# One transfer for both planes of a probability chunk, and a landing place of two pieces for the adjacency

## The chip, the cores and the metric

The kernel runs on one core of a Trainium2 chip. Five engines work beside each other, each through its own queue in program order: TensorE (PE in the profile; PEld is its weight load), VectorE (DVE), ScalarE (ACT), GpSimd (POOL), and SyncE (SP), which issues the transfers here. They wait for each other by counters (semaphores). The metric is the device time of one execution in microseconds (us); less is better.

## What is computed

Two graph layers over 4096 nodes with 256 features; `adj` is a 4096 x 4096 matrix of zeros and ones in f32. The first layer is masked attention with eight heads of 64; the second averages over neighbours. Cut to what matters here:

```python
adj1 = maximum(adj, eye)
q, k, v = x @ Wqs[h], x @ Wks[h], x @ Wvs[h]                  # per head
scores = q @ k.T / 8 + 0.01 * eye - 1e16 * (1 - adj1)
att = softmax(scores, axis=-1)
x = layernorm(x + sum_h att[h] @ v[h] @ Wo[h])
h_neigh = (adj / (adj.sum(1) + 1e-5)) @ x
x = layernorm(x + relu(h_neigh @ W_neigh.T + b_neigh + x @ W_self.T + b_self))
```

## The kernel before

The rows are cut into 32 tiles of 128, and each tile goes through eight heads. The unit of the schedule is a slot: one head of one tile. A head has a row of 4096 scores per partition, in four chunks of 1024 (c = 0 to 3). Each engine's `slot(t, h)` lists by hand what it does in that slot, for up to three heads at once: VectorE masks head g+2, ScalarE exponentiates head g+1, TensorE turns and multiplies head g.

The way of one head: TensorE computes the scores (L533). VectorE adds the mask chunk `addmask` and takes the row maximum (`add_mask`, L952) into `prob`. ScalarE exponentiates in place (`exps`, L756), chunks in the order 3, 0, 2, 1. The probabilities must then be turned (keys onto partitions) and split into a high and a low f16 plane. Chunks 0 and 1 are turned by TensorE (`turn`, L553), and ScalarE and VectorE make the planes from the result (`high` L768, `low` L964). Chunks 2 and 3 (`CROSS`; i = 0 and i = 1) are split first and turned by transfers: the high plane by ScalarE for i = 0 (L763) and by POOL for i = 1 (CAST, L448), the low planes of both by POOL (L454), and then SP issues a DMA transpose of each plane into `crossT` (`cross_high` L313, `cross_low` L317), four in a slot. TensorE multiplies with the values: `values` (L564) for chunks 0 and 1, `cross_values` (L573) first for i = 1 and later in the slot for i = 0.

Where the planes lie: both high planes in the last quarter of `flank`; a low plane in place, over the first half of its own chunk of `prob`. `prob` has two buffers, so VectorE's masking of head g+2 in chunk 2 or 3 waits until the transfers of head g have read it (`crossed`, L950). A high plane is written anew each slot, behind the transfers of the head before (`crossed`, L447 and L762).

The mask of a tile is needed anew every eight slots: VectorE uses it first for head 0 of the next tile, in slot 6. The f32 adjacency rows come in four pieces of 128 x 1024, 512 KB each; POOL makes -1e16 or 0 of them (`write_mask`, L441). Pieces 1 to 3 land ahead of time in the first three quarters of `flank`. Piece 0 lands in the mask's own chunk 0, which is free only when the last head of the tile has been masked there: SP's `next_piece` waits for that in slot 5 (L304). VectorE also raises the diagonal in the chunk that holds it (L937).

SP is one queue: transposes, pieces, the next tile's queries (`next_q`, four loads each in slots 4 and 6, L280), and each tile's rows in and out share its program order. After the attention it loads the second layer's weights (L377) and rows (L385) and the first 2 MB adjacency tile (L389).

Of the kernel before, what the change touches and what calls it, by code (L numbers as in the profile page):

```python
# [6 lines left out]
CHUNK = 1024  # L7
# [14 lines left out]
def gnn_two_layers(nc, x, adj, Wks, Wqs, Wvs, Wo, W_neigh, b_neigh, W_self, b_self, out):  # L22
# [37 lines left out]
    with ExitStack() as ctx:  # L60
# [31 lines left out]
        landing = flank[:, 0:3 * CHUNK].rearrange("p (i n) -> p i n", i=3)  # L92
        high_plane = flank[:, 3 * CHUNK:N].bitcast(F16).rearrange("p (i n) -> p i n", i=len(CROSS))
        adj32 = [addmask[:, :], flank[:, :]]

        def low_plane(h, i):
            first = CROSS[i] * CHUNK
            return prob[:, h % 2, first:first + CHUNK // 2].bitcast(F16)
# [149 lines left out]
        def _(sp):  # L248
# [14 lines left out]
            def load_piece(t, c):  # L263
                to = addmask[:, 0:CHUNK] if c == 0 else landing[:, c - 1, :]
                sp.dma_start(to, adj_rows[t][:, c * CHUNK:(c + 1) * CHUNK]).then_inc(piece_loaded[c], 16)

            for c in range(NC):
                load_piece(0, c)
# [63 lines left out]
            def slot(t, h):  # L332
                g1, h1, _ = head(t, h, 1)
                g2, _, _ = head(t, h, 2)
# [12 lines left out]
                if h == 1 and more:  # L347
# [841 lines left out]
```

## Time and profile before

| | us |
|---|---|
| median of 3 runs | 2957.73 (2957.07 to 2964.36) |
| the profiled execution, its own time | 2957.38 |
| its span, first to last instruction | 2955.6 |
| TensorE busy in the span | 2862.6 (97%) |
| VectorE, ScalarE, POOL busy | 2285.8, 2288.4, 1491.1 |

The attention phase lies between some 190 and 2595 us of the span, the projections before it, the second layer behind. TensorE's granted clock is 0.997 of full speed over the span. The busy share of TensorE says that it is the engine to look at; where it stands is read from the stretches and the timeline below.

### The profile page before, as it was taken

How to read it: one execution, taken by the hardware profiler on the slowest of the kernel's cores; microseconds unless marked ns; L12 is line 12 of the kernel's file. 1: busy time of each engine (PE TensorE's matmuls, PEld its weight loads, DVE VectorE, ACT ScalarE, POOL GpSimd, SP SyncE). 2: the span in 40 equal slices, each digit the busy share in tenths (PEclk: the TensorE clock that was granted, in tenths of full speed). 3: DMA queues.
4: the chain of work that ended last, by engine and by line, in shares of the span. 5: the costliest groups of instructions: out<-in, count | busy, mean ns of one | idle time of the engine just before them, and what ended most of it. 6: DMA issues, size and time to landing. Idle time of an engine off the chain costs nothing.

```text
span 2955.6 us, 81790 instructions
## 1 busy us (share of the span) xinstructions
PE 2862.6 (97%) x27656; PEld 2094.1 (71%) x27656; DVE 2285.8 (77%) x4839; ACT 2288.4 (77%) x3970; POOL 1491.1 (50%) x904
## 2 busy tenths in 40 slices
PE   8989999999999999999999999999999999989999
PEld 4447777777777777777777777777777777745555
DVE  2358888888888888888888888888888888845555
ACT  3248888888888888888888888888888888845654
POOL 0016666666666666666666666666666666600000
PEclk9999999999999999999999999999999999999999
DMA  5628777777777777777777777777777777655674
GB/s 194 150 50 149 142 147 148 148 150 149 150 151 152 151 152 152 152 152 152 151 150 150 150 152 152 150 153 153 153 153 153 153 153 153 124 172 204 252 265 156
DMA packets 1206276, 460.88 MB, mean 156 GB/s; under 512 B 1161936, under 2 KB 1183696, under 8 KB 1200080
## 3 DMA queue, kind: packets, MB, share of 16 engines
q1 hardware_dynamic: 1206224, 460.23, 71.0%
q8 instruction: 27, 0.44, 0.1%
q14 instruction: 25, 0.20, 0.0%
HBM read 166.46 MB, written 16.78 MB: 62 GB/s over the span
## 4 chain that ended last, share of the span: by engine, by line
PE 79%; DMA 6%; SPq 6%; issue 3%; DVE 3%; POOL 2%; ACT 1%; DVEq 0%; POOLq 0%; ACTq 0%
PE banks L533 24%; PE banks L564 12%; PE banks L553 12%; PE banks L573 12%; PE banks L699 7%; DMA crossT<-prob 4%; PE banks L508 4%; SPq L280 3%; PE banks L688 2%; PE banks L590 2%; PE banks L667 2%; DMA addmask<-in_adj_dram 2%; SPq L313 2%; PE banks L517 1%; DVE probT L964 1%
## 5 line engine op out<-in xcount | busy, mean ns | idle before, releaser
L952 DVE CUSTOM_DVE_ANT_0 prob<-banks,addmask 128x1024 f32<-128x1024 f32 x1024 | 1242.0, 1219 | 235.4 <-PE banks L533 139.3
L756 ACT ACTIVATE prob<-prob,neg_max 128x1024 f32<-128x1024 f32 x1024 | 1168.3, 1152 | 19.1 <-DVE neg_max L959 19.1
L454 POOL TENSOR_TENSOR prob<-prob,flank 128x1024 f16<-128x1024 f32 x512 | 1095.7, 2143 | 138.8 <-ACT flank L763 103.1
L964 DVE TENSOR_TENSOR probT<-banks,probT 128x512 f16<-128x512 f32 x1024 | 676.4, 681 | 33.3 <-ACT probT L768 33.3
L448 POOL CAST flank<-prob 128x1024 f16<-128x1024 f32 x256 | 265.6, 1037 | 852.5 <-ACT prob L756 846.4
L564 PEld LDWEIGHTS banks<-vstack,probT 128*128 128x128 f16 x8192 | 510.7, 98 | 177.7 <-DVE probT L964 53.7
L564 PE MATMUL banks<-vstack,probT 128*128 128x128 f16 x8192 | 583.4, 219 | 49.7 <-DVE probT L964 49.5
L533 PE MATMUL banks<-kstack,q_hi 128*128 128x512 f16 x2048 | 611.2, 380 | 11.6 <-DVE chunk_max L952 5.4
L533 PE MATMUL banks<-kstack,q_lo 128*128 128x512 f16 x2048 | 610.7, 380 | 0.0
L768 ACT ACTIVATE probT<-banks 128x512 f16<-128x512 f32 x1024 | 554.9, 596 | 33.4 <-PE banks L553 1.0
L573 PEld LDWEIGHTS banks<-vstack,crossT 128*128 128x128 f16 x8192 | 498.9, 98 | 72.3 <-DMA crossT<-prob 11.4
L573 PE MATMUL banks<-vstack,crossT 128*128 128x128 f16 x8192 | 542.2, 219 | 6.2 <-DMA crossT<-prob 5.4
L553 PE MATMUL banks<-ident,prob 128*128 128x128 f32 x4096 | 533.9, 273 | 1.5 <-ACT prob L756 1.5
L553 PEld LDWEIGHTS banks<-ident,prob 128*128 128x128 f32 x4096 | 438.6, 140 | 1.9 <-ACT prob L756 1.7
L533 PEld LDWEIGHTS banks<-kstack,q_lo 128*128 128x128 f16 x2048 | 200.8, 98 | 242.9 <-issue 2.3
L774 ACT ACTIVATE row_low<-banks,inv_sum 128x64 f32<-128x64 f32 x256 | 80.4, 314 | 290.9 <-PE banks L564 290.9
L763 ACT ACTIVATE flank<-prob 128x1024 f16<-128x1024 f32 x256 | 271.5, 1061 | 5.4 <-DMA crossT<-prob 4.6
L699 PE MATMUL banks<-vstack 128*128 128x512 f16 x1024 | 241.2, 379 | 0.0
L533 PEld LDWEIGHTS banks<-kstack,q_hi 128*128 128x128 f16 x2048 | 177.2, 98 | 84.1 <-DVE chunk_max L952 16.7
L756 ACT ACTIVATION_READ_ACCUMULATOR prob<-prob,neg_max 128x1 f32 x1024 | 207.8, 203 | 0.0
L699 PEld LDWEIGHTS banks<-vstack 128*128 128x128 f16 x1024 | 95.0, 98 | 91.5
L1101 DVE COPY vstack<-banks 128x1024 f16<-128x1024 f16 x96 | 66.2, 691 | 80.6 <-PE banks L688 80.6
(81 smaller groups left out, 1643.0 us busy)
## 6 DMA issues: line engine op xcount, KB each, us to landing
flank<-in_adj_dram SPq DMA_DIRECT2D x96, 512.0 KB, 4.2
addmask<-in_adj_dram SPq DMA_DIRECT2D x16, 2048.0 KB, 7.7
flank<-in_adj_dram SPq DMA_DIRECT2D x16, 2048.0 KB, 9.5
addmask<-in_adj_dram SPq DMA_DIRECT2D x32, 512.0 KB, 4.5
q_planes<-vstack SPq DMA_DIRECT2D x8, 1024.0 KB, 5.8
q_hi<-q_planes SPq DMA_DIRECT2D x128, 64.0 KB, 2.4
q_lo<-q_planes SPq DMA_DIRECT2D x128, 64.0 KB, 2.4
kstack<-vstack SPq DMA_DIRECT2D x16, 512.0 KB, 8.2
```

Of the source, the lines that this page charges most:

```text
L448: pool.tensor_copy(high_plane[:, 1, :], prob[:, h % 2, 3 * CHUNK:N]).then_inc(plane_high_ready[1], 1)
L454: pool.tensor_tensor(low_plane(h, i), prob[:, h % 2, first:first + CHUNK], high_plane[:, i, :], ALU.subtract).then_inc(plane_low_ready[i], 1)
L533: mm = pe.matmul(score_ps[c % 2][:, b, :], q[:, h, :], kstack[:, h, c * CHUNK + b * SUB:c * CHUNK + (b + 1) * SUB], start=(part == 0), sto ...
L553: mm = pe.transpose(bank_of(s)[:, b * P:(b + 1) * P], prob[:, h % 2, m * P:(m + 1) * P], ident[:, :])
L564: mm = pe.matmul(av_ps, probT[:, s % NPT, b, part, :], vstack[:, h, s * BS + b, :], start=(s == 0 and b == 0 and part == 0), stop=(s == 2 ...
L573: mm = pe.matmul(av_ps, crossT[:, i, part, b, :], vstack[:, h, CROSS[i] * CB + b, :], start=False, stop=False)
L699: mm = pe.matmul(banks[:, 4 + i, :], adjT[i][:, m * P:(m + 1) * P], gsplit[:, m].rearrange("p s d -> p (s d)"), start=(m == 0), stop=(m == ...
L756: act.activation(cols, cols, ACT.Exp, bias=neg_max[:, h % 2:h % 2 + 1], accum_out=chunk_sum[:, h % 2, c:c + 1]).then_inc(exp_ready, 1)
L763: act.activation(high_plane[:, 0, :], prob[:, h % 2, 2 * CHUNK:3 * CHUNK], ACT.Copy).then_inc(plane_high_ready[0], 1)
L768: act.activation(probT[:, s % NPT, :, 0, :], bank_of(s).rearrange("p (b q) -> p b q", b=BS), ACT.Copy).then_inc(hi_ready, 1)
L952: dve.tensor_tensor_reduce(prob[:, h % 2, cols], score_ps[c % 2].rearrange("p b n -> p (b n)"), addmask[:, cols], 1.0, LOWEST, ALU.add, AL ...
L964: dve.tensor_tensor(probT[:, s % NPT, :, 1, :], bank_of(s).rearrange("p (b q) -> p b q", b=BS), probT[:, s % NPT, :, 0, :], ALU.subtract). ...
```

## The change

`flank` is divided anew: two places of 1024 for landing pieces instead of three, and in the second half the two planes of a chunk side by side (`planes[:, i, 0]` high, `planes[:, i, 1]` low), for both chunks. The low planes leave `prob`. One DMA transpose of 128 x 2048 turns both planes of a chunk (`cross`), issued when the low plane is written. Pieces land in place c % 2: pieces 0 and 1 a tile ahead, pieces 2 and 3 in slot 5, each when the mask piece before it in its place has been read. POOL writes masks 0 and 1 in slot 5 between its two low planes, and masks 2 and 3 in slot 6 between its CAST and the low planes. VectorE's wait before it overwrites chunks 2 and 3 is for the low plane's write. Waits that counted 32 per head count 16.

```diff
-        landing = flank[:, 0:3 * CHUNK].rearrange("p (i n) -> p i n", i=3)
-        high_plane = flank[:, 3 * CHUNK:N].bitcast(F16).rearrange("p (i n) -> p i n", i=len(CROSS))
+        landing = flank[:, 0:2 * CHUNK].rearrange("p (i n) -> p i n", i=2)
+        planes = flank[:, 2 * CHUNK:N].bitcast(F16).rearrange("p (i s n) -> p i s n", i=len(CROSS), s=2)
...
             def load_piece(t, c):
-                to = addmask[:, 0:CHUNK] if c == 0 else landing[:, c - 1, :]
-                sp.dma_start(to, adj_rows[t][:, c * CHUNK:(c + 1) * CHUNK]).then_inc(piece_loaded[c], 16)
+                sp.dma_start(landing[:, c % 2, :], adj_rows[t][:, c * CHUNK:(c + 1) * CHUNK]).then_inc(piece_loaded[c], 16)
             for c in range(NC):
+                if c >= 2:
+                    sp.wait_ge(mask_ready, c - 1)
                 load_piece(0, c)
...
             def next_piece(t, c):
-                if c == 0:
-                    wait_apart(sp, masked_ready, (t * H - 1) * NC + 1)
-                else:
-                    wait_apart(sp, mask_ready, (t - 1) * NC + c + 1)
+                wait_apart(sp, mask_ready, t * NC + c - 1)
                 load_piece(t, c)
-            def cross_high(g, i):
-                wait_apart(sp, plane_high_ready[i], g + 1)
+            def cross(g, i):
+                wait_apart(sp, plane_low_ready[i], g + 1)
                 if later(g, 1):
                     wait_apart(sp, av_done, (g - 1) * NAV + (2 if i == 1 else 4))
-                sp.dma_start_transpose(crossT[:, i, 0], high_plane[:, i, :]).then_inc(crossed[i], 16)
-            def cross_low(g, h, i):
-                wait_apart(sp, plane_low_ready[i], g + 1)
-                sp.dma_start_transpose(crossT[:, i, 1], low_plane(h, i)).then_inc(crossed[i], 16)
+                sp.dma_start_transpose(crossT[:, i].rearrange("p s b q -> p (s b) q"),
+                                       planes[:, i].rearrange("p s n -> p (s n)")).then_inc(crossed[i], 16)
...
             def slot(t, h):                                   # SP
+                if live(g1):
+                    cross(g1, 1)
                 if h == 5 and more:
-                    next_piece(t + 1, 0)
+                    next_piece(t + 1, 2)
+                    next_piece(t + 1, 3)
                 if live(g1):
-                    cross_low(g1, h1, 1)
-                    cross_high(g1, 0)
-                    cross_low(g1, h1, 0)
+                    cross(g1, 0)
                 if h == 7 and in_tiles and (not isinstance(t, int) or t + 2 < T):
-                    next_piece(t + 2, 1)
+                    next_piece(t + 2, 0)
                 if h == 0 and more:
-                    next_piece(t + 1, 2)
-                if h == 1 and more:
-                    next_piece(t + 1, 3)
+                    next_piece(t + 1, 1)
...
-                if live(g2):
-                    cross_high(g2, 1)
...
             def slot(t, h):                                   # POOL
                 if live(g1):
                     plane_high(g1, h1)
                 if h == 6 and more:
+                    write_mask(t + 1, 2)
                     write_mask(t + 1, 3)
                 if live(g1):
                     plane_low(g1, h1, 1)
-                    plane_low(g1, h1, 0)
                 if h == 5 and more:
                     write_mask(t + 1, 0)
                     write_mask(t + 1, 1)
-                    write_mask(t + 1, 2)
+                if live(g1):
+                    plane_low(g1, h1, 0)
...
                 if c in CROSS and later(g, 2):                # VectorE, add_mask
-                    wait_apart(dve, crossed[CROSS.index(c)], 32 * (g - 1))
+                    wait_apart(dve, plane_low_ready[CROSS.index(c)], g - 1)
```

On SP, slot 5 of the loop over tiles, before: the piece from `in_adj_dram`, then the low plane of chunk 3, the high and the low plane of chunk 2, and last the high plane of chunk 3 of the head after. L243 is `wait_apart`.

```order
L265 REGISTER_ALU [waits masked_ready]
L265 DMA addmask<-in_adj_dram 128x1024
L317 DMA_TRANSPOSE crossT<-prob 128x8x128 [waits plane_low_ready_1]
L243 REGISTER_ALU [waits plane_high_ready_0]
L313 DMA_TRANSPOSE crossT<-flank 128x8x128 [waits av_done]
L317 DMA_TRANSPOSE crossT<-prob 128x8x128 [waits plane_low_ready_0]
L243 REGISTER_ALU
L243 ISA [waits plane_high_ready_1]
L313 DMA_TRANSPOSE crossT<-flank 128x8x128 [waits av_done]
```

The same slot on SP now, where L239 is `wait_apart`:

```order
L239 ISA [waits plane_low_ready_1]
L308 DMA_TRANSPOSE crossT<-flank 128x16x128 [waits av_done]
L239 REGISTER_ALU
L260 ISA [waits mask_ready]
L260 DMA flank<-in_adj_dram 128x1024
L239 REGISTER_ALU
L260 ISA [waits mask_ready]
L260 DMA flank<-in_adj_dram 128x1024
L239 REGISTER_ALU [waits plane_low_ready_0]
L308 DMA_TRANSPOSE crossT<-flank 128x16x128 [waits av_done]
```

Two pieces now stand between the transposes of the two chunks, where one piece stood ahead of both low planes.

On POOL, the end of slot 5 and slot 6, before: both low planes of slot 5, masks 0, 1 and 2, and in slot 6 the CAST, mask 3 and the low planes.

```order
L454 TENSOR_TENSOR prob<-prob,flank 128x1024 [waits plane_high_ready_1]
L454 TENSOR_TENSOR prob<-prob,flank 128x1024 [waits plane_high_ready_0]
L243 ISA
L441 TENSOR_SCALAR addmask<-addmask 128x1024 [waits piece_loaded_0]
L243 ISA [waits piece_loaded_1]
L441 TENSOR_SCALAR addmask<-flank 128x1024 [waits masked_ready]
L243 REGISTER_ALU [waits piece_loaded_2]
L441 TENSOR_SCALAR addmask<-flank 128x1024 [waits masked_ready]
L243 ISA
L243 REGISTER_ALU [waits exp_ready]
L448 CAST flank<-prob 128x1024 [waits crossed_1]
L243 REGISTER_ALU [waits piece_loaded_3]
```

The same stretch on POOL now, down to the wait for piece 2 in slot 6:

```order
L441 TENSOR_TENSOR flank<-prob,flank 128x1024 [waits plane_high_ready_1]
L239 ISA
L239 ISA [waits piece_loaded_0]
L428 TENSOR_SCALAR addmask<-flank 128x1024 [waits masked_ready]
L239 REGISTER_ALU [waits piece_loaded_1]
L428 TENSOR_SCALAR addmask<-flank 128x1024 [waits masked_ready]
L441 TENSOR_TENSOR flank<-prob,flank 128x1024 [waits plane_high_ready_0]
L239 ISA
L239 REGISTER_ALU [waits exp_ready]
L435 CAST flank<-prob 128x1024 [waits crossed_1]
L239 REGISTER_ALU [waits piece_loaded_2]
L428 TENSOR_SCALAR addmask<-flank 128x1024 [waits masked_ready]
```

Masks 0 and 1 moved ahead of the low plane of chunk 2, and mask 2 moved behind the CAST of slot 6.

## Rows read from the trace of the kernel before

**Rows 1.** Slots, POOL's CAST to CAST: length, busy of PE, PEld, DVE, ACT, POOL.

```profile
1440.09:1448.87 8.78, 8.78 (x98) 6.87 (x97) 7.71 (x17) 7.82 (x15) 5.32 (x3) 1.00 0.67 135
1411.57:1422.52 10.95, 10.95 (x110) 8.81 (x109) 8.30 (x19) 8.42 (x16) 5.31 (x3) 1.00 0.85 174
```

**Rows 2.** Mask piece 0 (L441): count, min/median/max ns, first to last start, whole run, then 190:490.

```profile
L441 POOL TENSOR_SCALAR addmask<-addmask x32: 1046/1047/1063, 25.5 to 2508.8; 128x1024 f32<-128x1024 f32 x32
...
L441 POOL TENSOR_SCALAR addmask<-addmask x3: 1046/1046/1046, 263.1 to 417.5; 128x1024 f32<-128x1024 f32 x3
```

**Rows 3.** Waits over the whole run: waiter, awaited, us in total, times, longest.

```profile
POOL addmask L441 <- DMA addmask<-in_adj_dram: 105.1, 32, 23.3
...
PE banks L564 <- DVE probT L964: 49.5, 34, 2.6
```

**Rows 4.** Timeline of a seam: start, length, engine, line, operation, idle before.

```profile
1457.66 1.04 POOL L448 CAST flank<-prob 128x1024 f16<-128x1024 f32 x1 [3.07 <-ACT prob L756]
...
1457.99 1.06 PE L573 MATMUL banks<-vstack,crossT 128*128 128x128 f16 x16
...
1458.84 2.14 POOL L454 TENSOR_TENSOR prob<-prob,flank 128x1024 f16<-128x1024 f32 x1
...
1460.03 1.06 ACT L763 ACTIVATE flank<-prob 128x1024 f16<-128x1024 f32 x1
...
1460.19 1.06 PE L573 MATMUL banks<-vstack,crossT 128*128 128x128 f16 x16
...
1460.84 1.21 DVE L952 CUSTOM_DVE_ANT_0 prob<-banks,addmask 128x1024 f32<-128x1024 f32 x1
...
1461.23 2.14 POOL L454 TENSOR_TENSOR prob<-prob,flank 128x1024 f16<-128x1024 f32 x1 [0.25 <-ACT flank L763]
...
1465.86 1.05 POOL L441 TENSOR_SCALAR addmask<-addmask 128x1024 f32<-128x1024 f32 x1 [2.48 <-DMA addmask<-in_adj_dram]
...
1467.28 1.23 DVE L952 CUSTOM_DVE_ANT_0 prob<-banks,addmask 128x1024 f32<-128x1024 f32 x1 [2.48 <-PE banks L553]
```

**Rows 5.** SP's own timeline around the same seam, issues alone.

```profile
1443.57 1.23 SPq L317 DMA_TRANSPOSE crossT<-prob  x1
1445.01 1.23 SPq L313 DMA_TRANSPOSE crossT<-flank  x1
...
1456.58 1.39 SPq L280 DMA_DIRECT2D q_hi<-q_planes  x2
1458.16 1.29 SPq L280 DMA_DIRECT2D q_lo<-q_planes  x2
1459.76 1.26 SPq L313 DMA_TRANSPOSE crossT<-flank  x1
1461.37 0.36 SPq L265 DMA_DIRECT2D addmask<-in_adj_dram  x1
```

**Rows 6.** Bytes moved, 40 slices each, of 1441:1446, 1462:1466 and 1466:1470.

```profile
GB/s 0 0 0 0 0 0 0 0 0 0 0 0 0 12 158 225 225 215 211 211 213 201 188 185 54 0 0 0 0 8 143 223 227 219 207 211 197 221 170 162
...
GB/s 179 192 100 103 164 0 82 41 164 246 246 246 287 205 164 164 123 164 328 287 287 287 246 246 241 310 374 346 261 182 223 149 123 143 102 197 287 287 289 270
...
GB/s 287 289 289 289 189 133 294 292 289 274 254 241 248 238 195 212 210 197 220 223 161 195 52 0 0 0 0 0 0 0 0 0 0 0 0 0 0 0 0 0
```

**Rows 7.** DMA issues of the run: count, KB each, median us to landing.

```profile
flank<-in_adj_dram SPq DMA_DIRECT2D x96, 512.0 KB, 4.2
addmask<-in_adj_dram SPq DMA_DIRECT2D x16, 2048.0 KB, 7.7
...
crossT<-prob SPq DMA_TRANSPOSE x512, 3.2
```

**Rows 8.** Chain that ended last, at this seam and behind the last head.

```profile
1461.83 4.98 DMA crossT<-prob
...
2589.38 1.28 SPq L317
...
2602.61 13.34 DMA addmask<-in_adj_dram
```

More of the change, by code:

```diff
@@ L332, in slot @@
             def slot(t, h):
-                g1, h1, _ = head(t, h, 1)
-                g2, _, _ = head(t, h, 2)
+                g1, _, _ = head(t, h, 1)
                 in_tiles = later(t, 0)
                 more = in_tiles and (not isinstance(t, int) or t + 1 < T)
+                if live(g1):
+                    cross(g1, 1)
                 if h == 5 and more:
-                    next_piece(t + 1, 0)
+                    next_piece(t + 1, 2)
+                    next_piece(t + 1, 3)
                 if live(g1):
-                    cross_low(g1, h1, 1)
-                    cross_high(g1, 0)
-                    cross_low(g1, h1, 0)
+                    cross(g1, 0)
                 if h == 7 and in_tiles and (not isinstance(t, int) or t + 2 < T):
-                    next_piece(t + 2, 1)
+                    next_piece(t + 2, 0)
                 if h == 0 and more:
-                    next_piece(t + 1, 2)
-                if h == 1 and more:
-                    next_piece(t + 1, 3)
+                    next_piece(t + 1, 1)
                 if h == 2 and later(t, 1):
@@ L356, in slot @@
                     next_q(t, 1)
-                if live(g2):
-                    cross_high(g2, 1)
-            next_piece(1, 1)
-            for h in (H - 2, H - 1):
-                slot(-1, h)
+            next_piece(1, 0)
+            slot(-1, H - 1)
             for h in range(H):
@@ L391, in _ @@
             for i in range(2):
-                sp.wait_ge(crossed[i], 32 * T * H)
+                sp.wait_ge(crossed[i], 16 * T * H)
             sp.dma_start(adj32[1], adj_rows[1]).then_inc(adj1_loaded[1], 16)
@@ L437, in write_mask @@
                 wait_apart(pool, piece_loaded[c], 16 * t + 16)
-                if later(t, 1) and c > 0:
+                if later(t, 1):
                     wait_apart(pool, masked_ready, (t * H - 1) * NC + c + 1)
                 cols = slice(c * CHUNK, (c + 1) * CHUNK)
-                pool.tensor_scalar(addmask[:, cols], addmask[:, cols] if c == 0 else landing[:, c - 1, :],
+                pool.tensor_scalar(addmask[:, cols], landing[:, c % 2, :],
                                    -1.0, MASK_VAL, ALU.add, ALU.mult).then_inc(mask_ready, 1)
@@ L446, in plane_high @@
                 if later(g, 1):
-                    wait_apart(pool, crossed[1], 32 * g)
-                pool.tensor_copy(high_plane[:, 1, :], prob[:, h % 2, 3 * CHUNK:N]
+                    wait_apart(pool, crossed[1], 16 * g)
+                pool.tensor_copy(planes[:, 1, 0, :], prob[:, h % 2, 3 * CHUNK:N]
                                  ).then_inc(plane_high_ready[1], 1)
@@ L453, in plane_low @@
                 first = CROSS[i] * CHUNK
-                pool.tensor_tensor(low_plane(h, i), prob[:, h % 2, first:first + CHUNK], high_plane[:, i, :],
+                pool.tensor_tensor(planes[:, i, 1, :], prob[:, h % 2, first:first + CHUNK], planes[:, i, 0, :],
                                    ALU.subtract).then_inc(plane_low_ready[i], 1)
@@ L569, in cross_values @@
             def cross_values(g, h, i):
-                pe.wait_ge(crossed[i], 32 * (g + 1))
+                pe.wait_ge(crossed[i], 16 * (g + 1))
                 for b in range(CB):
@@ L761, in plane_high @@
                 if later(g, 1):
-                    act.wait_ge(crossed[0], 32 * g)
-                act.activation(high_plane[:, 0, :], prob[:, h % 2, 2 * CHUNK:3 * CHUNK], ACT.Copy
+                    act.wait_ge(crossed[0], 16 * g)
+                act.activation(planes[:, 0, 0, :], prob[:, h % 2, 2 * CHUNK:3 * CHUNK], ACT.Copy
                                ).then_inc(plane_high_ready[0], 1)
```

5 lines of the change are left out of this document (1 added, 4 removed).

## The prediction

> **What bounds the kernel now.** I read the views in this order: the table of stretches, the mask writes of one line, the waits, the timeline of one tile's seam, SP's own timeline, and the flow of bytes under it. In the attention phase the unit is one head, a slot. An ordinary slot takes 8.78 us, and TensorE works through all of it; the slot that carries the previous tile's output projection takes 10.95 us, again without a gap [rows 1]. So a tile of eight heads costs 7 x 8.78 + 10.95 = 72.41 us of TensorE's own work. Yet mask piece 0 is written at 263.1 us for the second tile and at 2508.8 us for the 32nd [rows 2], 30 periods of 74.86 us. The 2.45 us between the two figures are the seam between tiles: 31 seams, some 76 us, 2.6% of the time. Nothing else can be won in this phase without less TensorE work, and that the change leaves as it is.
>
> The seam's timeline [rows 4] shows the mechanism. In slot 5 of a tile (POOL's CAST at 1457.66) mask piece 0 is fetched straight into the mask's own place, so SP can ask for it only after the last head has used the old one, and in its program order it does so at 1461.37 [rows 5]. POOL can write the mask at 1465.86, after waiting 2.48 us; and VectorE, which does masking and low planes in one queue, stands 2.48 us before 1467.28 (the row names TensorE's turn as releaser, but mask 0 is what ended last, at 1465.86 + 1.05). Summed over the run POOL waits 105.1 us for these 32 pieces, and TensorE 49.5 us for VectorE's low planes [rows 3].
>
> **What goes.** Pieces 0 and 1 now wait in the two landing buffers a tile ahead, so POOL writes mask 0 right behind low plane 1: 1458.84 + 2.14 = 1460.98, so masks 0 and 1 stand by 1463.0 (two times 1.05, one behind the other), well ahead of 1467.28. The 2.45 us of each seam lose their cause, 31 x 2.45 = 76 us. VectorE's wait for a transpose before it overwrites a chunk becomes a wait for POOL, which comes earlier; in an ordinary slot it holds TensorE up by nothing [rows 1], so it gains nothing.
>
> **The merged transfer in an ordinary slot.** One plane's transpose takes SP 1.23 us to issue, and the next follows 0.21 us later (1443.57 + 1.23 to 1445.01, [rows 5]); it lands 3.2 us after its start [rows 7], and the first strip shows why [rows 6]: of the issue at 1441.56 (slices of 0.125 us) bytes move from 1442.7 to 1444.05, at about 210 GB/s, which is 256 KB in 1.24 us, the issue time itself. So the issue sets the pace, and the bytes end 1.24 us and the landing 2.0 us after the issue ends. No row shows a transpose of 512 KB. I take issue 2 x 1.23 = 2.47 us and landing 2.47 + 2.0 = 4.45 us; bounds: 3.2 us (the second half free) and 6.4 us (two whole landings, which would be the third rival below at its worst, 31 x 8 x 1.4 = 350 us more). Now the offsets from POOL's CAST, read in slot 5 [rows 4]: low plane 1 ends at +3.32, low plane 0 at +5.71. SP issues pair 1 at +3.4 and, when its issue is over, pair 0 at 3.4 + 2.47 + 0.21 = +6.1; they land at +7.9 and +10.55. Their users come one slot later: TensorE at 1457.99 and 1460.19, hence +9.1 and +11.3; POOL's next CAST at +8.8 and ScalarE's next high plane (1460.03) at +11.15, since both now overwrite a plane that the merged transfer reads. The slack left is 0.6 us at the least, so the ordinary slot stays at 8.78 us: a gain and a cost of 0. Against it stands the Trainium skill, "DMA: Bandwidth & Descriptors", section Rules for kernel authors, which tells one to issue a DMA early and wait late: holding the high plane back gives that up, and if the rule decided here, the time would be that of the third rival below. No row of before shows it deciding. Half as many issues on SP are worth nothing by themselves, as SP is only waited for through a transfer.
>
> **The seam after the change.** SP's program in slot 5 now reads: pair 1 of head 6, piece 2, piece 3, pair 0 of head 6. The q loads ahead of it don't delay it: in slot 4 pair 0's issue ends at 1457.66 - 8.78 + 6.1 + 2.47 = 1457.45, the four q loads took 2.87 us (1456.58 to 1458.16 + 1.29, [rows 5]), which with gaps gives 1460.6, before low plane 1 is ready. So:
> pair 1 issued 1461.06 to 1463.53, its bytes done at 1464.8, landed 1465.5, in time for 1457.99 + 8.78 = 1466.77.
> Piece 2 issued at 1463.87 (a load follows a transpose's issue by 0.35 us: 1459.76 + 1.26 to 1461.37), first bytes 1.1 us later as in the first strip, so 1464.97; piece 3 is issued at about 1464.5.
> Pair 0: low plane 0 comes behind masks 0 and 1 and ends near 1465.15, so SP issues it at 1465.25, but its bytes queue behind 1 MB of loads. How long these hold the queue: of the load issued at 1461.37 the first bytes come at 1462.5 (second strip, slices of 0.1 us), and the entries from there add up to its 512 KB near 1464.85 [rows 6], 2.35 us; a 2 MB load lands in 7.7 us where a 512 KB one takes 4.2 [rows 7], so each further 512 KB adds 1.17 us. Two pieces: 2.35 + 1.17 = 3.5 us, until 1468.5. Then the pair itself: the plane behind the load in before was issued at 1461.83 and landed 4.98 us later at 1466.81 [rows 8], its bytes done 0.75 us earlier (as 1444.05 stands to 1441.56 + 3.2), at 1466.05, so 1.2 us for it; the next plane, already queued, flowed at 289 GB/s (third strip, [rows 6]), 0.9 us. So 2.1 us, done at 1470.6, landed at 1471.35.
> TensorE wants pair 0 at 1460.19 + 8.78 = 1468.97 and stands 2.4 us. Nothing hides that: its queue is in order, and the fourth score block and the last values stand behind. Meanwhile masks 2 and 3 wait for their pieces (landed 1468.05 and 1469.2) and are ready at 1469.1 and 1470.3; VectorE asks for mask 2 a slot after 1460.84, at 1469.6, so this is covered by half a us, and mask 3 by TensorE's stall. Pair 1 of head 7 starts behind mask 3, near 1472.5, lands at 1477 and is wanted at 1466.77 + 8.78 + 2.4 = 1477.95; covered by 0.9 us. ScalarE's high plane 0 of head 7 waits until 1471.35 as well; the chunk that it exponentiates behind it is turned by TensorE only in slot 7, after the stall.
>
> **The ends.** The last pair 0 occupies SP to 2591.8 instead of 2589.38 + 1.28 = 2590.66, and the loads of the second layer, which are on the chain that ended last up to the load at 2602.61 [rows 8], move with it: +1.1 us. The first pair lands up to 4.45 - 3.2 = 1.25 us later than the first planes did, of which I take 0.8. SP's two new waits in the first loads are for masks written from 25.5 us on [rows 2], long before anything behind them is wanted: 0.
>
> **The sum.** The profiled execution took 2957.38 us, a span of 2955.6 and 1.8 around it, 0.35 below the median. The seam: 31 x (2.4 - 2.45) = -1.5. The ends: +1.9. Together 2957.4 + 0.4, about **2958 us**: one wait is replaced by another of the same size.
>
> **The rivals.**
> First, the seam is mostly cleared. The least that 1 MB can hold the queue is 2 x 1.17 = 2.35 us and the pair's least is 2 x 0.9 us: bytes done at 1469.1, landed 1469.9, stall 0.9 us. 31 x (0.9 - 2.45) = -48, so 2911 us. For it: the rest of a 2 MB load and queued planes do reach these rates. Against: a load alone never did, and piece 2 starts alone.
> Second, the seam grows. If the two loads don't overlap (2 x 2.35) and both planes take 1.2 us, the pair lands at 1472.8 and TensorE stands 3.85 us: 31 x 1.4 + 1.9 = +45, 3003 us.
> Third, slower everywhere: the plane buffer becomes a loop. ScalarE's high plane 0 (1.06 us), POOL's start (0.15) and low plane (2.14), SP's turn (0.4) and the merged landing L must fit 8.78 us, since the next high plane overwrites what the transfer reads: 3.75 + L. It decides from L = 5.0 us. If the bytes moved only once all is issued, L = 2.47 + 2.47 + 0.75 = 5.7, the slot costs 0.7 us more, 31 tiles of 8 cost 174 us: 3130 us. For it: the slack of 0.6 us is thin. Against: bytes move 1.1 us after an issue's start, before its 1.23 us are over [rows 5, 6].
>
> **How the numbers follow.** Forecast (stall 1.9 to 2.9 us, 2942 to 2974): 0.55. First rival, from 2942 down to 2911: 0.20. Second, from 2974 up to 3003: 0.13. Third: 0.12. Of the forecast 0.09 lie below 2949 and 0.09 above 2967; 0.3% is about what a measurement of this kernel can tell from no change. So faster 0.29, same 0.37, slower 0.34. The range leaves out the third rival and the ends of the other two: 2920 to 2998.
>
> **What would show it.** In the changed profile: POOL's masks 0 and 1 directly behind low plane 1, without a wait for a piece; TensorE's cross values (now L561) waiting some 2.4 us for a transpose once per tile; POOL waiting about 0.6 us for piece 2; a transpose's issue near 2.47 us and its landing near 4.45; ordinary slots of 8.78. The forecast is wrong if ordinary slots are longer, if the transpose overtakes the loads, or if the cross values wait under 2 or over 3 us.

## The result and the profile after

The changed kernel takes 3036.23 us (median of 4 runs, 3026.76 to 3051.31) against 2957.40 us before: 1.0266 of the time, 95% interval 1.0219 to 1.0312. The forecast was 2958 us in a range of 2920 to 2998, so the change costs 79 us where it was expected to cost nothing, and the time lies outside the range. The profiled execution is the longest of the four: 3051.3 us, a span of 3049.5, mean granted clock 0.980 (0.984 to 0.988 in the others; 0.997 in the span of before).

The first part of the page gives busy time and count of instructions, the sixth the landing of a transfer:

```profile
PE 2900.7 (95%) x27656; PEld 2128.0 (70%) x27656; DVE 2292.9 (75%) x4839; ACT 2288.2 (75%) x3970; POOL 1489.4 (49%) x904
...
crossT<-flank SPq DMA_TRANSPOSE x512, 4.5
```

TensorE issues the same 27656 matmuls as before, yet is busy for 2900.7 us instead of 2862.6. That is the first thing to see: 38.1 us are the same work done more slowly. Its idle time grew from 2955.6 - 2862.6 = 93.0 to 3049.5 - 2900.7 = 148.8 us, by 55.8. The two make up the 93.9 us between the profiled executions. So there are two causes to find.

The waits of the whole run say where TensorE is idle (waiter, awaited, us in total, times, longest):

```profile
ACT flank L751 <- DMA crossT<-flank: 118.5, 37, 4.3
PE banks L561 <- DMA crossT<-flank: 114.1, 39, 4.1
POOL addmask L428 <- DMA flank<-in_adj_dram: 89.2, 59, 23.0
```

VectorE's low planes, for which TensorE waited 49.5 us before [rows 3], are gone from the head of the list. In their place the cross values wait 114.1 us for a transpose, and ScalarE's high plane 0 waits for the same one. The slots, POOL's CAST to CAST as in [rows 1] (length, busy of PE, PEld, DVE, ACT, POOL, then granted clock):

```profile
1412.18:1420.96 8.78, 8.78 (x98) 6.87 (x97) 7.71 (x17) 7.82 (x15) 5.31 (x3) 1.00 0.70 137
1429.75:1444.13 14.38, 10.61 (x98) 8.07 (x97) 8.19 (x18) 7.94 (x15) 7.31 (x6) 0.88 0.79 156
1444.13:1452.91 8.78, 8.78 (x98) 6.87 (x97) 7.63 (x17) 7.82 (x15) 5.32 (x3) 1.00 0.65 128
```

An ordinary slot is still 8.78 us. All of the loss is in slot 6 of each tile: 5.6 us, at a granted clock of 0.88. The seam of that tile, first on POOL (to be laid beside [rows 4]):

```profile
1420.96 1.04 POOL L435 CAST flank<-prob 128x1024 f16<-128x1024 f32 x1 [3.08 <-ACT prob L744]
1422.14 2.13 POOL L441 TENSOR_TENSOR flank<-prob,flank 128x1024 f16<-128x1024 f32 x1
1424.24 2.06 POOL L428 TENSOR_SCALAR addmask<-flank 128x1024 f32<-128x1024 f32 x2
1426.26 2.14 POOL L441 TENSOR_TENSOR flank<-prob,flank 128x1024 f16<-128x1024 f32 x1
1429.75 1.04 POOL L435 CAST flank<-prob 128x1024 f16<-128x1024 f32 x1 [1.34 <-ACT prob L744]
1432.00 1.04 POOL L428 TENSOR_SCALAR addmask<-flank 128x1024 f32<-128x1024 f32 x1 [1.21 <-DMA flank<-in_adj_dram]
1434.43 1.04 POOL L428 TENSOR_SCALAR addmask<-flank 128x1024 f32<-128x1024 f32 x1 [1.39 <-DMA flank<-in_adj_dram]
```

On SP's queue (issues alone, as [rows 5]):

```profile
1424.49 2.03 SPq L308 DMA_TRANSPOSE crossT<-flank  x1
1426.86 1.43 SPq L260 DMA_DIRECT2D flank<-in_adj_dram  x2
1428.60 13.77 SPq L308 DMA_TRANSPOSE crossT<-flank  x3
```

And on TensorE:

```profile
1431.85 0.59 PE L521 MATMUL banks<-kstack,q_lo 128*128 128x512 f16 x2
1436.22 1.07 PE L561 MATMUL banks<-vstack,crossT 128*128 128x128 f16 x16 [3.77 <-DMA crossT<-flank]
...
1438.46 1.91 PE L552 MATMUL banks<-vstack,probT 128*128 128x128 f16 x16
```

Masks 0 and 1 follow low plane 1 without a wait: the old seam is gone. But pair 0, issued at 1428.60 behind the two pieces, lands at 1436.2, and TensorE stands 3.77 us. Behind the stall the sixteen value matmuls of L552 take 1.91 us; in an ordinary slot they take 1.06. The chain that ended last names the same link in tile after tile (start, length):

```profile
1428.60 7.58 DMA crossT<-flank
...
1585.23 7.53 DMA crossT<-flank
...
1664.03 7.90 DMA crossT<-flank
...
1742.39 6.39 DMA crossT<-flank
```

### The profile page after: what moved, and what is told of

It reads as the page before. It is cut to its first block, busy times and chain, and to the rows that moved or that the text cites. A ratio compares the mean times of both kernels' runs of the same rounds, so it can differ in the third digit from the quotient of the medians.

```text
span 3049.5 us, 80559 instructions
## 1 busy us (share of the span) xinstructions
PE 2900.7 (95%) x27656; PEld 2128.0 (70%) x27656; DVE 2292.9 (75%) x4839; ACT 2288.2 (75%) x3970; POOL 1489.4 (49%) x904
## 4 chain that ended last, share of the span: by engine, by line
PE 80%; DMA 10%; POOL 4%; DVE 3%; issue 2%; SPq 1%; ACT 1%; POOLq 0%; DVEq 0%; ACTq 0%
PE banks L521 24%; PE banks L552 12%; PE banks L561 12%; PE banks L541 12%; DMA crossT<-flank 8%; PE banks L687 7%; PE banks L496 4%; POOL flank L441 3%; PE banks L676 2%; PE banks L578 2%; PE banks L655 2%; PE banks L505 1%; POOL addmask L428 1%; DVE prob L940 1%; DVE probT L952 1%
## 5 line engine op out<-in xcount | busy, mean ns | idle before, releaser
L441 POOL TENSOR_TENSOR flank<-prob,flank 128x1024 f16<-128x1024 f32 x512 | 1093.3, 2138 | 135.6 <-ACT flank L751 99.7
L561 PE MATMUL banks<-vstack,crossT 128*128 128x128 f16 x8192 | 551.5, 221 | 114.1 <-DMA crossT<-flank 114.1
L561 PEld LDWEIGHTS banks<-vstack,crossT 128*128 128x128 f16 x8192 | 505.5, 99 | 184.5 <-DMA crossT<-flank 133.5
L521 PE MATMUL banks<-kstack,q_hi 128*128 128x512 f16 x2048 | 618.7, 384 | 6.5 <-DMA wreg<-in_L_gnn_Wo_dram 5.1
L552 PEld LDWEIGHTS banks<-vstack,probT 128*128 128x128 f16 x8192 | 530.5, 100 | 130.3 <-issue 14.9
L521 PE MATMUL banks<-kstack,q_lo 128*128 128x512 f16 x2048 | 621.2, 385 | 0.0
L552 PE MATMUL banks<-vstack,probT 128*128 128x128 f16 x8192 | 601.3, 223 | 1.9 <-DVE probT L952 1.9
L428 POOL TENSOR_SCALAR addmask<-flank 128x1024 f32<-128x1024 f32 x128 | 132.7, 1045 | 98.1 <-DMA flank<-in_adj_dram 89.2
```

The costliest lines, as they stand in the source:

```text
L441: pool.tensor_tensor(planes[:, i, 1, :], prob[:, h % 2, first:first + CHUNK], planes[:, i, 0, :], ALU.subtract).then_inc(plane_low_ready[i ...
L521: mm = pe.matmul(score_ps[c % 2][:, b, :], q[:, h, :], kstack[:, h, c * CHUNK + b * SUB:c * CHUNK + (b + 1) * SUB], start=(part == 0), sto ...
L552: mm = pe.matmul(av_ps, probT[:, s % NPT, b, part, :], vstack[:, h, s * BS + b, :], start=(s == 0 and b == 0 and part == 0), stop=(s == 2 ...
L561: mm = pe.matmul(av_ps, crossT[:, i, part, b, :], vstack[:, h, CROSS[i] * CB + b, :], start=False, stop=False)
```

## The experiments

Theory A: pair 0 queues behind 1 MB of loads, and a stall that long costs granted clock on top. Rival B: the merged transfer by itself is the cause. Rival C: it is POOL's order, masks 0 and 1 ahead of low plane 0. After the first eight runs Theory D and Rival E came in for one question that was left.

### How many loads stand in the queue

In `e1` both pieces of slot 5 are left out, as below; in `e2` only piece 3:

```diff
                 if h == 5 and more:                # SP, slot(t, h)
-                    next_piece(t + 1, 2)
-                    next_piece(t + 1, 3)
```

> The changed kernel without the two loads of slot 5: pieces 2 and 3 are not fetched after the first tile, and masks 2 and 3 are made of the pieces 0 and 1 that lie there, so a quarter of a tile's adjacency is used twice and the rest left out. Merged transposes, POOL's order and all waits on TensorE stay. Theory A (pair 0 queues behind 1 MB of loads; the stall of 3.8 us then costs clock): without the loads pair 0 lands 4.5 us after low plane 0, some 0.7 us late, no drop of the granted clock, 2957 - 31 x (2.45 - 0.7) + 2 = about 2905 us. Rival B (the merged transfer itself, landing 4.5 instead of 3.2 us and holding both planes, is what costs): about 3030 us as in the changed kernel. Rival C (POOL's masks 0 and 1 ahead of low plane 0 are what costs): a stall of 2 us or more remains, 2945 us or more.

> The changed kernel with one of the two loads of slot 5: piece 3 is not fetched after the first tile, mask 3 is made of piece 1 once more, so an eighth of the mask's input is wrong and half the late bytes are left out. Theory A: the stall lies between that of no load (0.7 us) and of two (3.8 us); by my sum for one load (2.35 us of queue, 2.1 us for the pair) about 1.5 us; 2930 us, clock hardly lower. Rivals B and C: within 20 us of the run without late loads if that is slow, thus above 2945 us.

Measured: 2921.40 us with no load (ratio to before 0.9873, 0.9852 to 0.9895) and 2957.15 with one (0.9996, 0.9987 to 1.0006); with two it is 3036.23. The waits at the cross values, of `e1` and of `e2`:

```profile
PE banks L558 <- DMA crossT<-flank: 24.5, 43, 1.9
```

```profile
PE banks L560 <- DMA crossT<-flank: 59.6, 66, 2.2
```

The loads are what counts: 24.5, 59.6 and 114.1 us of waiting for none, one and two. The first costs 36 us of time and the second 79, and in `e1` and `e2` the granted clock stays at 0.996 to 0.999. Both came out above what Theory A gave, by 16 and 27 us, so something else is lost too, 0.5 and 0.9 us per tile.

### The loads behind the pair

```diff
                 if live(g1):                       # SP, slot(t, h)
                     cross(g1, 1)
+                    cross(g1, 0)
                 if h == 5 and more:
                     next_piece(t + 1, 2)
                     next_piece(t + 1, 3)
-                if live(g1):
-                    cross(g1, 0)
```

> The changed kernel with SP's order in slot 5 turned: pair 1, pair 0, then pieces 2 and 3. Theory A: pair 0 of head 6 is late by only some 0.7 us, but the pieces land 3 us later, so POOL, which keeps masks 2 and 3 ahead of its low planes, makes low plane 1 of head 7 some 4 us later, and TensorE stands about 5 us for that pair in slot 7: the stall moves by a slot and grows, 3050 to 3110 us. Rival C (POOL's order alone): no slower than the changed kernel, 3030 us. A gain would say that the order on SP was all there was to it: about 2905 us.

Measured: 3114.90 us, ratio 1.0532 (1.0497 to 1.0567), a little above the upper end. In the tile shown TensorE stands 3.09 us for the pair of head 7 and 1.34 us for VectorE before it, where Theory A had some 5 us at the pair alone. POOL at that seam:

```profile
1397.59 1.05 POOL L428 TENSOR_SCALAR addmask<-flank 128x1024 f32<-128x1024 f32 x1 [5.00 <-DMA flank<-in_adj_dram]
1398.85 1.05 POOL L428 TENSOR_SCALAR addmask<-flank 128x1024 f32<-128x1024 f32 x1 [0.21 <-DMA flank<-in_adj_dram]
```

Its SP issued the two pieces at 1392.67, with no transpose behind them in the queue:

```profile
1392.67 1.40 SPq L260 DMA_DIRECT2D flank<-in_adj_dram  x2
```

So this run also measures two pieces that nothing follows. Over all 31 seams, from the issue of piece 2 to the start of a mask, the medians are 4.96 us (mask 2) and 6.26 us (mask 3). In the changed kernel, where pair 0 is queued behind the pieces, they are 5.59 and 7.52. So the pieces come later with a transfer queued behind them. How much later is not the same in every run, as `e9` shows below.

### POOL's order, without the loads

```diff
                 if live(g1):                       # POOL, slot(t, h), in the kernel of e1
                     plane_low(g1, h1, 1)
+                    plane_low(g1, h1, 0)
                 if h == 5 and more:
                     write_mask(t + 1, 0)
                     write_mask(t + 1, 1)
-                if live(g1):
-                    plane_low(g1, h1, 0)
```

> The kernel without the loads of pieces 2 and 3 (masks 2 and 3 are made from the old content of the landing places, so the adjacency is partly wrong), and in slot 5 POOL writes low plane 0 ahead of masks 0 and 1 instead of behind them. It measures what is left beside the loads. Theory A: POOL's order costs only the 0.5 us per tile that TensorE still waited without the loads, 15 us, perhaps up to 1 us per tile with what follows in the next slots: 2890 to 2908 us. Rival C (masks 0 and 1 ahead of low plane 0 are a main part of the loss): 2881 us or less, the time before without its seams. Rival B (the merged transfers cost something in every slot): no change, 2915 to 2923 us.

Measured: 2922.27 us (0.9875, 0.9856 to 0.9894), no change. Rival C falls, and with it the guess that the order costs half a microsecond per tile. Rival B gave this number, but not for its reason, since the ordinary slots of `e1` and `e8` are 8.78 us like all others. The seam of `e8` still costs 1.0 us per tile (its slot takes 10.00 us in the median, the one behind it 8.55). It shows at POOL's CAST of slot 7:

```profile
1371.30 2.06 POOL L425 TENSOR_SCALAR addmask<-flank 128x1024 f32<-128x1024 f32 x2
1373.33 4.27 POOL L438 TENSOR_TENSOR flank<-prob,flank 128x1024 f16<-128x1024 f32 x2
1380.27 1.04 POOL L432 CAST flank<-prob 128x1024 f16<-128x1024 f32 x1 [2.66 <-DMA crossT<-flank]
```

Masks 2 and 3 of slot 6 push both low planes back by 2 us, and the CAST then waits for the merged pair made from the first. That this wait is the whole of what remains was not tried.

### The merge, undone whole and by halves

`e5` keeps the landing place of two pieces and POOL's order, with a transfer for each plane as before:

```diff
-                    cross(g1, 1)                   # SP, slot(t, h)
+                    cross_low(g1, h1, 1)
                 if h == 5 and more:
                     next_piece(t + 1, 2)
                     next_piece(t + 1, 3)
-                    cross(g1, 0)
+                    cross_high(g1, 0)
+                    cross_low(g1, h1, 0)
...
+                if live(g2):
+                    cross_high(g2, 1)
```

> The change without its first half: the landing place of two pieces and POOL's order as in the changed kernel (masks 0 and 1 ahead of low plane 0, pieces 2 and 3 between the transposes of the two chunks in slot 5), but each plane turned by a transfer of its own and the low planes back in prob, as before. Theory A (the transposes of chunk 2 stand behind 1 MB of loads in SP's queue, TensorE waits for them, and a stall that long costs granted clock as well): nearly as slow as the changed kernel, 2990 to 3045 us, TensorE waiting 3 to 4 us per tile at the cross values of chunk 2, mean granted clock under 0.992. Rival B (the merged transfer itself makes the stall): at most 2960 us, TensorE waiting under 1.5 us per tile. If two transposes are slower behind loads than one, it comes out above 3045.

Measured: 2962.86 us (1.0014, 1.0002 to 1.0025), clock 0.993 to 0.996. A seam of TensorE:

```profile
1395.68 1.07 PE L572 MATMUL banks<-vstack,crossT 128*128 128x128 f16 x16 [1.88 <-DMA crossT<-prob]
```

Theory A's number was missed by 27 us at least: the landing place alone takes the old seam away and puts one that costs as much in its place (a stall of 1.80 us in the median), and the merge makes the other 73 us. Neither theory had that; Rival B, with at most 2960 us and a wait under 1.5, came nearer, but `e1` has the merge too and lost nothing like it: the merge costs this where the loads stand beside it. Two further kernels ask which merge: chunk 3's, which stands ahead of the pieces, or chunk 2's, which stands behind them. `e9` splits chunk 3 alone, and its high plane is turned early:

```diff
-                    cross(g1, 1)                   # SP, slot(t, h)
+                    cross_plane(g1, 1, 1)          # low plane
...
+                if live(g2):
+                    cross_plane(g2, 1, 0)          # high plane of the next head
```

> The changed kernel with the transfer of chunk 3 alone split again: its high plane is turned as soon as POOL's CAST has written it, ahead of the loads of pieces 2 and 3, and only its low plane (256 KB) is left right before them. Chunk 2 keeps the merged transfer behind the loads. It asks which of the two merged transfers costs the 73 us between the kernel with two transposes (2963) and the changed one (3036). Theory D (what counts is how many bytes stand in the queue at the seam: 256 KB less ahead of the loads, so that loads and pair 0 start 1.2 to 1.5 us earlier): TensorE waits 2.0 to 2.5 us per tile instead of 3.8, the granted clock stays at 0.99 or more, 2955 to 2985 us. Rival E (a merged transfer behind loads is slow in itself): 3020 to 3040 us.

`e10` splits chunk 2 alone; both of its planes stay behind the pieces:

```diff
-                    cross(g1, 0)                   # SP, slot(t, h)
+                    cross_plane(g1, 0, 0)
+                    cross_plane(g1, 0, 1)
```

> The changed kernel with the transfer of chunk 2 alone split again: its high plane and its low plane are turned one behind the other, both behind the loads of pieces 2 and 3. Chunk 3 keeps the merged transfer ahead of them. Theory D (the bytes in the queue at the seam count, and these are the same): TensorE still waits 3.4 to 3.9 us per tile, 3015 to 3045 us. Rival E (a merged transfer behind loads is slow in itself): TensorE waits about 1.9 us, 2950 to 2975 us.

Measured: 2972.45 us for `e9` (1.0038, 1.0022 to 1.0055; clock 0.992 to 0.993) and 3017.95 for `e10` (1.0191, 1.0163 to 1.0219; clock 0.985 to 0.988). A seam of TensorE in each, `e9` first:

```profile
1324.58 1.07 PE L571 MATMUL banks<-vstack,crossT 128*128 128x128 f16 x16 [2.41 <-DMA crossT<-flank]
```

```profile
1343.25 1.89 PE L568 MATMUL banks<-vstack,crossT 128*128 128x128 f16 x16 [2.91 <-DMA crossT<-flank]
```

Both are as Theory D had them in time. Taking 256 KB out of the way ahead of the pieces is worth some 64 us, splitting the transfer behind them some 18 (the kernel before stood 4 us higher beside these two runs than beside the changed kernel). The stalls of `e10`, 2.92 us in the median, are shorter than D's 3.4 to 3.9, so a little of Rival E stays: in `e10` mask 3 follows mask 2 by 1.31 us (median of the seams in which mask 2 waits for its piece), in the changed kernel by 1.82, in `e3` by 1.23. But it is not the large transpose behind the pieces alone: `e9` has the same one there, and its mask 3 follows by 1.30, and comes 6.26 us after the issue of piece 2, as in `e3`. The pieces were slowest where both neighbours were large. Nor do the bytes ahead explain all of D's gain: in `e9` the transfer ahead lands 1.54 us after the issue of piece 2 instead of 2.12, and from there mask 3 still comes sooner, after 4.74 us instead of 5.44. Why was not settled.

### The granted clock

`e6` shortens the stall, by putting the last score block ahead of the cross values:

```diff
-                if live(g):                        # TensorE, slot(t, h)
-                    cross_values(g, h, 0)
                 if live(g2):
                     scores(g2, h2, t2, 3)
                 if live(g):
+                    cross_values(g, h, 0)
                     values(g, h, 3)
```

> The changed kernel with TensorE's last score block of a slot (0.87 us of matmuls) put ahead of the cross values of chunk 2 in every slot, so that at the seam this work lies under the wait. Theory A: the wait at the cross values shrinks from 3.8 to about 2.9 us, which is 31 x 0.87 = 27 us, and since a shorter wait leaves the granted clock higher, more than that comes back: 2965 to 3000 us, mean granted clock 0.985 to 0.997. If only the wait counts and the clock stays where it was (0.98 to 0.988): 3005 to 3015 us. If the score block that is asked for earlier waits for VectorE instead: 3025 us or more.

`e7` leaves the transfer as late as it is and lets TensorE work while it waits, by computing score block 2 of slot 6 four times:

```diff
-                    scores(g2, h2, t2, 2)          # TensorE, slot(t, h)
+                    scores(g2, h2, t2, 2, repeats=4 if h == 6 else 1)
```

> The changed kernel, but in slot 6 of each tile TensorE computes score block 2 four times over into the same place before it hands it on: 12 more matmuls, 2.6 us, ahead of the cross values of chunk 2 and so within the 3.8 us of the wait. The transfer they wait for is untouched. If the granted clock is lost because TensorE stands idle (Theory A), the wait left is some 1.2 us, the granted clock is 0.995 or more and the time falls although more is computed: 2985 to 3000 us (the changed kernel's span times its clock, 2988 us, is what the wait alone makes). If the clock has nothing to do with the idle time: 3020 to 3045 us, clock 0.98 to 0.988. If the extra matmuls don't fit under the wait: above 3045 us.

Measured: `e7` 3004.71 us (1.0147, 1.0127 to 1.0167), clock 0.998 in all four runs. It issues 384 matmuls more than the changed kernel (28040), some 83 us at 0.87 us for four, and is 31.5 us faster. Its seam slot, and the wait in it:

```profile
1335.15:1347.63 12.48, 11.55 (x111) 7.97 (x109) 8.10 (x18) 7.95 (x15) 7.33 (x5) 1.00 0.76 162
```

```profile
1341.48 1.07 PE L562 MATMUL banks<-vstack,crossT 128*128 128x128 f16 x16 [0.93 <-DMA crossT<-flank]
```

The transfer ends nearly as late as ever and the clock is 1.00. So of the 79 us, 47.5 (3004.7 - 2957.2) are the wait, and 31.5 came back with the clock. Some 4 of these 31.5 are the transfer's: over the 31 seams TensorE resumes 14.86 us after the CAST of slot 5 in `e7`, 15.00 in the changed kernel (means). The seam of the changed kernel cut into the work before the stall, the stall, and the work behind it, and below them the seam slot of another tile (columns as above, clock third from the end):

```profile
1426.15:1432.45 6.30, 6.30 (x63) 4.60 (x60) 5.50 (x14) 5.75 (x11) 3.74 (x4) 1.00 0.98 222
1432.45:1436.22 3.77, 0.00 (x0) 0.00 (x0) 2.08 (x4) 0.02 (x1) 2.38 (x3) 1.00 0.95 162
1436.22:1440.17 3.95, 3.95 (x37) 3.12 (x37) 1.25 (x3) 2.17 (x3) 3.44 (x2) 0.66 0.33 63
...
1739.94:1751.49 11.55, 8.96 (x99) 6.79 (x97) 8.10 (x18) 7.94 (x14) 8.76 (x7) 1.00 0.76 174
```

After 3.77 us of idleness the granted clock is 0.66 over the next 3.95 us; a 2 us stretch within them, 1438 to 1440, stands at 0.50, the 1.2 GHz level. In the other tile TensorE stood for 2.59 us, and the slot has 1.00 throughout. But the length of the stall does not decide alone. Here is a seam of the same run that kept its clock, the wait and then the 4 us behind it:

```profile
1282.42 1.07 PE L561 MATMUL banks<-vstack,crossT 128*128 128x128 f16 x16 [3.75 <-DMA crossT<-flank]
```

```profile
1282.40:1286.40 4.00, 3.98 (x49) 3.50 (x50) 1.63 (x5) 3.18 (x6) 3.48 (x2) 1.00 0.33 63
```

Over the 31 seams the clock fell at 24, with stalls of 2.91 to 4.10 us, and kept 1.00 at 7, with stalls of 2.50 to 3.75. What tells the two apart was not tried. The Trainium skill, "TensorE: Matmul & The Clock Gate", section HAM oscillation — how this bites in real kernels, describes a loop whose wait for a DMA makes the next piece of work start at the low clock, in every round. The trace agrees, with 0.66 behind the stall shown, but not in every round: the fall came at 24 of the 31 seams, and here the measurement decides.

`e6` came to 3020.28 us (1.0205, 1.0185 to 1.0225), in none of its three brackets (it lies between the second and the third), clock 0.988 to 0.990. An ordinary slot of it:

```profile
1313.54:1322.45 8.91, 8.91 (x98) 6.79 (x97) 7.71 (x17) 7.83 (x15) 5.31 (x4) 1.00 0.67 131
```

The new order makes five slots of a tile 0.13 us longer, 31 x 5 x 0.13 = 20 us (the slot with the output projection stays at 10.95, the one behind the seam is no longer), and the kernel is still 16 us faster than the changed one. So the seams gave back about 36 us where the moved work alone is 27. The difference is smaller than the spread of the changed kernel's own runs, so `e6` does not show the clock's share; `e7` does.

### A version that is faster than both

Before, with three landing places that the pieces share in turn: pieces 0 to 2 wait a tile ahead, and only piece 3 is loaded in slot 5, behind the transposes of head 6, which stay four. POOL writes masks 0 to 2 behind both low planes, and mask 3 in slot 6 between them.

```diff
-                to = addmask[:, 0:CHUNK] if c == 0 else landing[:, c - 1, :]
-                sp.dma_start(to, adj_rows[t][:, c * CHUNK:(c + 1) * CHUNK]).then_inc(piece_loaded[c], 16)
+                sp.dma_start(landing[:, c % 3, :], adj_rows[t][:, c * CHUNK:(c + 1) * CHUNK]).then_inc(piece_loaded[c], 16)
...
-                if h == 5 and more:                # SP, slot(t, h)
-                    next_piece(t + 1, 0)
                 if live(g1):
                     cross_low(g1, h1, 1)
                     cross_high(g1, 0)
                     cross_low(g1, h1, 0)
+                if h == 5 and more:
+                    next_piece(t + 1, 3)
```

> The kernel before with another late piece: separate transposes as before, three landing places, pieces 0 to 2 a tile ahead, and piece 3 fetched into place 0 in slot 5, when mask 0 has been written and behind the transposes of head 6; POOL writes masks 0 to 2 at the end of slot 5, and mask 3 in slot 6 between its low planes. Nothing is left out. Theory A: no transfer wanted in slot 6 stands behind a load, and no mask waits for one (mask 3 is ready near 1470.8 and wanted at 1471.1 in the time of the kernel before), so the seam falls from 2.45 us to at most 0.5: 2885 to 2900 us, faster than both. If late loads cost through the flow of bytes wherever they stand, the seam stays at 1.5 us or more: 2925 us or more.

Measured: 2910.64 us (2909.51 to 2912.56), ratio 0.9834 (0.9813 to 0.9855). That is 47 us below before and 11 above the upper end of what was expected. The last slots of a tile now run through in the eight tiles with the diagonal in chunk 2, as here:

```profile
1440.85:1449.63 8.78, 8.78 (x98) 6.87 (x97) 7.84 (x18) 7.82 (x15) 6.33 (x4) 1.00 0.82 170
1449.63:1458.42 8.79, 8.79 (x99) 6.88 (x97) 7.65 (x17) 7.83 (x15) 5.33 (x4) 1.00 0.75 148
```

What is left stands in eight tiles whose seam slot takes 10.54 to 10.56 us, those with the diagonal in chunk 1, and in the last eight, with 9.98 to 10.38; the first seven have some 9.0. `e11` tried to mend the eight by writing masks 0 and 1 between the low planes:

```diff
+                if h == 5 and more:                # POOL, slot(t, h)
+                    write_mask(t + 1, 0)
+                    write_mask(t + 1, 1)
                 if live(g1):
                     plane_low(g1, h1, 0)
                 if h == 5 and more:
-                    write_mask(t + 1, 0)
-                    write_mask(t + 1, 1)
                     write_mask(t + 1, 2)
```

> The kernel with three landing places and separate transposes that beat both (2910.6 us), with masks 0 and 1 of slot 5 written between POOL's two low planes, as the changed kernel does it, instead of behind both. There the seam still costs 1.8 us in the tiles whose diagonal lies in chunk 1 (VectorE asks for mask 1, raises its diagonal, and only then adds it). If the earlier masks 0 and 1 are what is missing: 8 x 1.8 us less, about 2896 us. If the low plane of chunk 2, which now comes 2.06 us later, becomes late for ScalarE and TensorE instead (it has about 2 us of slack): 2908 to 2925 us.

Measured: 2936.97 us (0.9925, 0.9903 to 0.9948), 26 us worse than `e4` and slower than either line of the expectation. The eight tiles still take 10.55 us each, and nearly all others became slower. By the waits it was neither ScalarE nor TensorE that became late by the transposes, but POOL by piece 3, whose load stands behind the delayed low plane 0 in SP's queue; no run tried this by itself. POOL's wait for its pieces in `e4`, then in `e11`:

```profile
POOL addmask L442 <- DMA flank<-in_adj_dram: 30.4, 12, 24.0
```

```profile
POOL addmask L442 <- DMA flank<-in_adj_dram: 65.4, 28, 23.0
```

## Why the prediction was wrong, step by step

**What bounds the kernel, and what goes: held.** Masks 0 and 1 stand right behind low plane 1, without a wait, and `e4`, which takes the same wait away without the merge, wins 47 of the 76 us.

**The merged transfer in an ordinary slot: held.** Landing 4.5 us where 4.45 was taken; the issue is shorter, 1.96 us in the median where 2.47 was taken; ordinary slots 8.78. The third rival did not come.

**The seam after the change: the mechanism held, its size failed.** Pair 0 does queue behind the pieces and TensorE does stand at the cross values. The step that failed is the one that prices how long the pieces hold the queue, "two pieces: 2.35 + 1.17 = 3.5 us". Its first half came from a piece with transposes behind it, its second from how much longer a 2 MB load takes than a 512 KB one. Measured from the issue of piece 2, mask 2 came after 5.59 us (median of 31 seams) where the working had 4.18, and mask 3 after 7.52 where it had 5.33: 2.2 us more. About 0.5 of these are pair 1 ahead, which landed 2.12 us after that issue where the working had 1.63. From its landing mask 3 took 5.44 us where the working had 3.70; with nothing queued behind, in `e3`, 4.19 remain, and with the same pair behind but half the bytes ahead, in `e9`, 4.74. So the price hangs on the neighbours on both sides, and how the rest divides stays open. The pair behind took somewhat less than its 2.15 us: TensorE resumed 9.31 us after piece 2's issue where the working had 7.48. In the seam shown piece 2 was issued 0.3 us sooner after the CAST than worked out, and TensorE came to its wait 0.2 us later, so that 9.36 - 7.48 - 0.5 = 1.4 us are added to the 2.4 of the working: 3.77. The median of the 31 seams is 3.55 (2.5 to 4.1).

The second rival, at 3003 us, had the price: two loads that gain nothing from each other, a stall of 3.85 us. It got 0.13, because the rate of a long load was taken for the rate of two short ones. `e7`, the changed kernel without its clock loss, is at 3004.7. That its sum came so near is partly luck: it had piece 3 landed 6.55 us after the issue of piece 2, where mask 3 came after 7.52, and 2.4 us for the pair, where 1.79 were measured. And its reason held only in part: with nothing queued behind, the second piece follows the first by 1.23 us in `e3`, near the 1.17 of the working.

**What is missing altogether: the granted clock.** Every term was worked out as if matmuls took the same time behind a stall of any length. The trace of before, at 0.997 over its span and with stalls of at most 2.6 us at its seams [rows 3], does hold such rows, at two of its 31 seams. This is one of them, and the prediction did not look at it:

```profile
422.80:426.20 3.40, 3.40 (x22) 2.31 (x20) 2.81 (x6) 0.00 (x0) 3.40 (x2) 0.50 0.47 92
```

```profile
422.01 0.62 PE L564 MATMUL banks<-vstack,probT 128*128 128x128 f16 x8 [2.47 <-DVE probT L964]
423.87 1.91 PE L573 MATMUL banks<-vstack,crossT 128*128 128x128 f16 x16
```

Some 27 to 31.5 us of the result are this term, and no rival held it. Without it, as in `e7`, the time would still have been 7 us above the range.

**The ends:** 0.6 us were added ahead of the first slot and 0.6 behind the last, 1.2 where 1.9 were taken. The slots outside the seams, which were put at nothing, took some 3.5 us more in all, most of it in the first two tiles.

**Issuing early.** The rule of the Trainium skill that the prediction weighed, "DMA: Bandwidth & Descriptors", section Rules for kernel authors, is to issue a transfer early and wait for it late; the prediction tested it at the wrong place. In an ordinary slot holding the high plane back costs nothing. At the seam it does: `e9`, which issues chunk 3's high plane early again, is 64 us faster than the changed kernel.

## What to carry to other kernels

Merging two transfers into one also moves the first one's bytes to the time of the second. Ask what stands in the same queue at the one place where it is full, and price that place by rows of transfers that have the same neighbours ahead of them and behind them. And when a stall on TensorE is forecast to grow from two to four microseconds, its length is not the whole price: look at the granted clock of the work behind it, stall by stall and not by the mean of the span.

## What the runs showed of the hardware

How long two loads hold SP's queue depended on the transposes on both sides of them: mask 3 came 7.52 us after the issue of piece 2 with 512 KB ahead and 512 KB behind, 6.26 with 512 KB ahead and none behind (`e3`), and 6.26 with 256 KB ahead and 512 KB behind (`e9`). The issue of a transpose is not a fixed cost, either. All merged transposes of the changed kernel (min, median, max of the issue in ns):

```profile
L308 SPq DMA_TRANSPOSE crossT<-flank x512: 1317/1956/5749, 207.4 to 2682.5; - x171
```

In the seam shown, pair 0's issue took 5.45 us behind the two loads, so SP could do nothing else meanwhile. And TensorE's granted clock fell to its 1.2 GHz level behind 24 of the 31 stalls of the changed kernel, though not by their length alone: it kept 1.00 behind one of 3.75 us and fell behind one of 2.91, and before it fell behind one of 2.47. It was 0.998 over a whole run in which TensorE computed something useless for most of each wait.
